# Neighbourhood attention's masks made a stage earlier, and its first row of queries and keys loaded a stage earlier

**Profile.** How to read it: one execution, slowest core, us unless ns; L and a number is a source line. 1 busy time by engine, 2 the same in 40 slices (tenths; PEclk the granted TensorE clock), 3 DMA queues, 4 the chain that set the end, 5 groups by cost and what they waited for, 6 DMA issues and landing times. The chain is left out here.

```text
span 1544.6 us, 31841 instructions
## 1 busy us (share of the span) xinstructions
PE 1392.2 (90%) x10300; PEld 1233.1 (80%) x10300; DVE 1015.6 (66%) x2319; ACT 726.4 (47%) x1920; POOL 368.9 (24%) x522
## 2 busy tenths in 40 slices
PE   3991999999799779999999899997599999999998
PEld 3991777676589569967777699996299999999998
DVE  4651999999789654456651388887256666666664
ACT  3551777777455335444442266663133333333332
POOL 1002222222212164012200245553103222222110
PEclk8995999999889879999999999999799999999999
DMA  6688787787111046025510000000210100200000
GB/s 205 237 313 261 233 269 250 254 263 251 58 55 49 24 163 168 0 74 118 115 30 1 4 1 1 1 0 1 55 56 1 55 11 31 67 10 0 4 29 31
DMA packets 100544, 144.80 MB, mean 94 GB/s; under 512 B 15194, under 2 KB 86170, under 8 KB 98914
## 3 DMA queue, kind: packets, MB, share of 16 engines
q1 hardware_dynamic: 88546, 105.64, 20.8%
q0 software_dynamic: 11904, 37.97, 9.3%
HBM read 97.71 MB, written 44.48 MB: 92 GB/s over the span
## 5 line engine op out<-in xcount | busy, mean ns | idle before, releaser
L2116 ACT ACTIVATE moe_hid<-banks,moe_b 128x384 f32<-128x384 f32 x192 | 111.8, 582 | 268.4 <-PE banks L121 268.4
L749 ACT ACTIVATE na_probs<-banks,na_neg_max 96x252 f32<-96x252 f32 x384 | 176.0, 461 | 81.0 <-DVE na_neg_max L686 70.7
L2157 DVE CAST moe_hid_hi<-moe_hid 128x384 fp32r<-128x384 f32 x192 | 106.5, 555 | 150.4 <-ACT moe_hid L2116 148.8
L686 DVE TENSOR_REDUCE na_neg_max<-banks 96x2 f32<-96x504 f32 x192 | 128.3, 669 | 24.1 <-PE banks L598 24.1
L119 PE MATMUL banks<-moe_y_hi,moe_w_hi 128*128 128x384 f32 x384 | 132.3, 345 | 12.1 <-DVE moe_w_lo L2181 12.0
L2159 DVE TENSOR_TENSOR moe_hid_lo<-moe_hid,moe_hid_hi 128x384 fp32r<-128x384 f32 x192 | 129.4, 674 | 6.7
L119 PE MATMUL banks<-moe_hid_hi,moe_w_hi 128*128 128x384 f32 x384 | 130.2, 339 | 0.0
L120 PE MATMUL banks<-moe_y_lo,moe_w_hi 128*128 128x384 f32 x384 | 129.9, 338 | 0.0
L121 PE MATMUL banks<-moe_y_hi,moe_w_lo 128*128 128x384 f32 x384 | 129.8, 338 | 0.0
L121 PE MATMUL banks<-moe_hid_hi,moe_w_lo 128*128 128x384 f32 x384 | 129.1, 336 | 0.0
L120 PE MATMUL banks<-moe_hid_lo,moe_w_hi 128*128 128x384 f32 x384 | 129.1, 336 | 0.0
(11 more groups left out here) (297 smaller groups left out, 3441.9 us busy)
## 6 DMA issues: line engine op xcount, KB each, us to landing
na_k_w<-k_parts SPq DMA_DIRECT2D x24, 672.0 KB, 7.4
k_w<-k_parts POOLq DMA_DIRECT2D x48, 288.0 KB, 7.7
na_v_w<-v_pad SPq DMA_DIRECT2D x96, 126.0 KB
q_parts<-qkv_qk SPq DMA_DIRECT2D x24, 384.0 KB, 3.3
k_parts<-qkv_qk SPq DMA_DIRECT2D x24, 384.0 KB, 3.8
na_q_w<-q_parts SPq DMA_DIRECT2D x24, 384.0 KB, 6.7
moe_raw_w<-in_w SPq DMA_DIRECT2D x8, 1024.0 KB
na_k_w<-k_parts POOLq DMA_DIRECT2D x12, 672.0 KB, 6.1
```

What stands on the lines that cost most here:

```text
L686: nc.vector.tensor_reduce(neg_max[:, c, 2 * p:2 * p + 2], banks[0:QT, S_BANK + p, 0:2 * KEYS].rearrange("p (e m) -> p e m", e=2), axis=AX. ...
L749: nc.scalar.activation(probs[:, p % 2, e, :], banks[0:QT, S_BANK + p, e * KEYS:(e + 1) * KEYS], ACT.Exp, bias=neg_max[:, c, h:h + 1], accu ...
L2116: nc.scalar.activation(hid[:, m % RAW, :], banks[:, H_BANK + m % 2, 0:GRP], ACT.Gelu, bias=b1[:, n, m:m + 1]).then_inc(h_act, 1)
L2157: nc.vector.tensor_copy(hid_hi[:, m % RING, :], hid[:, m % RAW, :]).then_inc(hid_hi_ready, 1)
```

**Old kernel.**

| what | us |
|---|---|
| median of 3 runs | 1543.52 |
| profiled execution: its own time | 1546.11 |
| profiled execution: span | 1544.6 |
| TensorE busy in it | 1392.2 (90%) |
| first projection starts | 39.91 |
| third stage's first instruction (a DMA issue) | 124.51 |
| third stage's first matmul (line 598) | 150.62 |
| TensorE idle before that matmul | 32.58 |
| VectorE busy from 180 to 200 us | 19.86 |

**Computes.**

```python
x = x + _L0_conv_ref(_gn(x), L0_conv_w_qkv, L0_conv_w_out)
...
def _L0_conv_ref(x, w_qkv, w_out):
    qkv = (x @ w_qkv).reshape(n, h, w, 3, N_HEADS, D_HEAD)
    qkv = jnp.transpose(qkv, (3, 0, 4, 1, 2, 5))
    q, k, v = (qkv[0], qkv[1], qkv[2])
    q = q / jnp.asarray(D_HEAD, q.dtype) ** 0.5
    ih = _nbhd_idx(h, KSIZE)
    iw = _nbhd_idx(w, KSIZE)
    ...
    k_nb = k[:, :, IH, IW, :]
    logits = jnp.einsum('nghwe,nghwabe->nghwab', q, k_nb)
    ...
    attn = jax.nn.softmax(logits, axis=-1).reshape(n, N_HEADS, h, w, KSIZE, KSIZE)
    v_nb = v[:, :, IH, IW, :]
    o = jnp.einsum('nghwab,nghwabe->nghwe', attn, v_nb)
    ...
    return o @ w_out
```

**Patch.** The mask factors are made in the first stage. Their two big products are then used in the second: `bad` is copied there into both slots of the key buffer, and after the first two groups' stores have landed, the first row's queries and keys (and its `hot_rows`) are loaded there too, four transfers on SyncE's queue ahead of the third group's stores and three on GpSimd's. The third stage starts with the second row's loads. The query and key buffers now live across the three stages; to make room, the first layer's weights and some of the second stage's buffers move into a region that is used later (`resid`). Buffer and semaphore declarations of the third stage that only moved are left out below, as is the removed copy of `make_hot`, whose text is the same.

```diff
--- before.py
+++ after.py
@@ -159,6 +159,12 @@
         group_avg = sb("group_avg", [P, P])
+        HOT0, MID = PARTS * DH, 2 * TC
+        hot = sb("hot", [P, 3, TC, QR, QC], F32R)
+        col_bad = sb("col_bad", [P, WR, SIDE], BF16)
...
@@ -179,6 +185,15 @@
                         sp.dma_start(k.wqkv0[:, :, :], k.w_qkv0.rearrange("(j p) n -> p j n", p=P)).then_inc(avg_landed, 16)
                         sp.dma_start(k.wout0[:, :, :], k.w_out0.rearrange("(j p) n -> p j n", p=P)).then_inc(avg_landed, 16)
 
+                sp.dma_start(row_bad[:, :], bass.AP(k.mask_dram.tensor, (MID + 1) * QT * KEYS, [[QC * KEYS, QR], [1, KEYS]]).bitcast(BF16)
+                             ).then_inc(bad_landed, 16)
+                sp.wait_ge(cleared, 1)
+                with nc.allow_non_contiguous_dma(reason="rows of eighteen mask values, once"):
+                    for c in range(TC):
+                        p0 = HOT0 + QR + (c % 2) * QC
+                        sp.dma_start(col_bad[p0:p0 + QC, :, COL0[c]:COL0[c] + WC],
+                                     bass.AP(k.mask_dram.tensor, (MID + c) * QT * KEYS, [[KEYS, QC], [0, WR], [1, WC]]).bitcast(BF16)
+                                     ).then_inc(bad_landed, 16)
                 sp.dma_start(k.w_in[:, :, :], k.w_qkv1.rearrange("(i p) d -> p i d", p=P)).then_inc(k.w1_landed, 16)
                 sp.dma_start(k.w_o[:, :, :], k.w_out1.rearrange("(i p) d -> p i d", p=P)).then_inc(k.w1_landed, 16)
                 with nc.allow_non_contiguous_dma(reason="256 scale and shift values, one to a partition"):
@@ -214,17 +229,48 @@
                         for j in range(CH):
                             last = nc.scalar.copy(k.xT[:, j, bass.ds((SLOTS * i + s) * GRP, GRP)], banks[:, 2 * s + j, 0:GRP])
                         last.then_inc(x_copied, 1)
+                act.wait_ge(bad_landed, 16 * (1 + TC))
+                nc.scalar.copy(k.bad[HOT0:, :, :], col_bad[HOT0:, :, :]).then_inc(cols_set, 1)
+                act.wait_ge(cols_set, 1)
+                rows_of = row_bad[:, :].rearrange("p (r c) -> p r c", c=WC)[:, :, 0:1]
+                nc.scalar.copy(k.bad[HOT0:HOT0 + QR, :, :], rows_of.to_broadcast([QR, WR, SIDE])).then_inc(bad_made, 1)
 
             @block.gpsimd
             def _(pool):
+                nc.gpsimd.memset(col_bad[HOT0:, :, :], 0.0).then_inc(cleared, 1)
+                pool.wait_ge(cleared, 1)
                 nc.gpsimd.memset(neg_half[:, :], -0.5).then_inc(half_ready, 1)
                 nc.gpsimd.memset(k.neg_half[:, :], -0.5).then_inc(half_ready, 1)
+                pool.wait_ge(hot_made, 1)
+                for i in range(TR):
+                    kind = 1 if i % (TR // B) == 0 else 2 if i % (TR // B) == TR // B - 1 else 0
+                    pool.dma_start(k.hot_rows[i].bitcast(F32), hot[HOT0:, kind, :, :, :].rearrange("p c r x -> p (c r x)").bitcast(F32)
+                                   ).then_inc(hot_stored, 16)
                 pool.wait_ge(half_ready, 2)
                 pool.wait_ge(var_ready, 1)
                 nc.gpsimd.tensor_tensor(k.gn_scale[:, :], square[:, :], neg_half[:, :], ALU.pow).then_inc(rstd_ready, 1)
+                pool.wait_ge(hot_stored, 16 * TR)
 
             @block.vector
             def _(dve):
+                def make_hot():
+
+                    for par in range(2):
+                        of_col = k.ident[HOT0:, HOT0 + QR + par * QC:HOT0 + QR + (par + 1) * QC].unsqueeze(1)
+                        for kind, pieces in enumerate((((0, QR, None),), ((0, 3, 3), (3, QR, None)), ((0, 5, None), (5, QR, 4)))):
+                            for r0, r1, to in pieces:
+                                n = r1 - r0
+                                if to is None:
+                                    of_row = k.ident[HOT0:, HOT0 + r0:HOT0 + r1].unsqueeze(2).to_broadcast([P - HOT0, n, QC])
+                                else:
+                                    of_row = k.ident[HOT0:, HOT0 + to:HOT0 + to + 1].unsqueeze(2).to_broadcast([P - HOT0, n, QC])
+                                for c in range(par, TC, 2):
+                                    last = nc.vector.tensor_tensor(hot[HOT0:, kind, c, r0:r1, :], of_col.to_broadcast([P - HOT0, n, QC]), of_row,
+                                                                   ALU.add)
+                    last.then_inc(hot_made, 1)
+
+                dve.wait_ge(const_landed, 16)
+                make_hot()
                 for i in turns(dve, NG // SLOTS, 1):
                     for s in range(SLOTS):
                         wait_apart(dve, k.spare, (x_copied, SLOTS * i + s + 1))
@@ -260,18 +306,31 @@
 
 
 
+def load_window_part(k, eng, i, s, part, landed):
+
+    for of, parts, to, cols in ((k.q_parts, Q_PARTS, k.na_q, GRP), (k.k_parts, K_PARTS, k.na_k, WR * SIDE)):
+        eng.dma_start(to[part:P:PARTS + 1, s, :, :].bitcast(F32),
+                      of[parts[part], :, bass.ds(GRP * i, cols)].rearrange("(h d) n -> d h n", d=DH).bitcast(F32)).then_inc(landed, 16)
+
+
+def load_hot_rows(k, pool, i, s):
+
+    hot0 = PARTS * DH
+    pool.dma_start(k.na_q[PARTS:P:PARTS + 1, s, :, :].bitcast(F32),
+                   k.hot_rows[bass.ds(i, 1), :, :].rearrange("o p n -> p o n").bitcast(F32).to_broadcast([P - hot0, HEADS, GRP])
+                   ).then_inc(k.high_landed[s], 16)
...
 def neighbourhood_qkv(k):
 
 
     nc, banks = k.nc, k.banks
     ctx, sb, sem = stage(k, "qkv0")
     with ctx:
-        xn = sb("xn", [P, 2, CH, GRP])
+        xn, v_sb, zeros = k.xn, k.v_sb, k.zeros
         xn_hi, xn_lo = sb("xn_hi", [P, 2, CH, GRP], F32R), sb("xn_lo", [P, 2, CH, GRP], F32R)
         w_hi, w_lo = sb("w_hi", [P, CH, 3 * D], F32R), sb("w_lo", [P, CH, 3 * D], F32R)
         qk = sb("qk", [P, 2, 2 * CH, 2, GRP], F32R)
...
@@ -299,12 +358,21 @@
 
             return part.rearrange("p (r c x) -> p c r x", c=TC, x=QC)
 
+        def first_row_stored(eng):
+
+            eng.wait_ge(pad_stored, 96)
+            eng.wait_ge(qk_stored[0], 64)
+            eng.wait_ge(qk_stored[1], 64)
+
         with stage_block(k, "qkv0") as block:
             @block.gpsimd
             def _(pool):
                 nc.gpsimd.memset(zeros[:, :], 0.0).then_inc(zero_ready, 1)
                 pool.wait_ge(w_hi_ready, 1)
                 nc.gpsimd.tensor_tensor(w_lo[:, :, :], k.wqkv0[:, :, :], w_hi[:, :, :].bitcast(F32), ALU.subtract).then_inc(w_ready, 1)
+                first_row_stored(pool)
+                load_window_part(k, pool, 0, 0, 2, k.high_landed[0])
+                load_hot_rows(k, pool, 0, 0)
 
             @block.sync
             def _(sp):
@@ -315,6 +383,10 @@
                     for l in range(2):
                         sp.dma_start(k_dram[l, :, r0:r0 + pad].rearrange("(m p) n -> p m n", p=P),
                                      zeros[:, :].rearrange("p (m n) -> p m n", m=CH)).then_inc(pad_stored, 16)
+                for s in range(2):
+                    sp.dma_start(k.na_k[PARTS:P:PARTS + 1, s, :, :].bitcast(F32),
+                                 k.bad[PARTS * DH:, :, :].rearrange("p r c -> p (r c)").bitcast(F32).unsqueeze(1).to_broadcast([P - PARTS * DH, HEADS, WR * SIDE])
+                                 ).then_inc(k.bad_set, 16)
                 for b, i in pairs(sp):
                     for s in range(2):
                         g = 2 * i + s
@@ -326,6 +398,10 @@
                                          qk[:, s, CH:, l, :].bitcast(F32)).then_inc(qk_stored[s], 16)
                         sp.wait_ge(v_out, GT * (g + 1))
                         sp.dma_start(v_view[g], v_sb[:, s, :, :]).then_inc(v_stored[s], 16)
+                    if b == 0 and isinstance(i, int) and i == 0:
+                        first_row_stored(sp)
+                        for part in range(2):
+                            load_window_part(k, sp, 0, 0, part, k.qk_landed[0])
                 sp.wait_ge(pad_stored, 96)
                 for s in range(2):
                     sp.wait_ge(qk_stored[s], 64 * (NG // 2))
...
         with stage_block(k, "na") as block:
             @block.sync
             def _(sp):
                 def load_qk(i, s):
                     wait(sp, qk_done, SPT * (i - 1))
                     for part in range(2):
-                        load_part(sp, i, s, part, k.q_parts, Q_PARTS, q_w, GRP, qk_landed[s])
-                        load_part(sp, i, s, part, k.k_parts, K_PARTS, k_w, WR * SIDE, qk_landed[s])
-
-                sp.dma_start(row_bad[:, :], bass.AP(k.mask_dram.tensor, (MID + 1) * QT * KEYS, [[QC * KEYS, QR], [1, KEYS]]).bitcast(BF16)
-                             ).then_inc(bad_landed, 16)
-                sp.wait_ge(cleared, 1)
-                with nc.allow_non_contiguous_dma(reason="rows of eighteen mask values, once"):
-                    for c in range(TC):
-                        p0 = HOT0 + QR + (c % 2) * QC
-                        sp.dma_start(col_bad[p0:p0 + QC, :, COL0[c]:COL0[c] + WC],
```

(70 more changed lines are left out.)

**Estimate beforehand.** Where the change acts, a hand-over, not any engine's work, was taken to bound the kernel: 26 us less 6.5 less 1 is 18.5 us gain; 1543.5 less 18.5 is 1525 us, 8 times in 10 between 1516 and 1534.

**Outcome.** New time over old: 0.9919, so faster.

Over six runs each, before and after on the same chip, the kernel takes 1534.32 us (1531.74 to 1537.74) against 1547.31 us (1542.22 to 1550.79). The ratio is 0.9919, with a 95% interval of 0.9893 to 0.9945: 12.5 us faster, with 8.5 to 16.6 us inside the interval. The forecast was 1525 us and 18.5 us of gain. The profiled executions differ by 12.8 us (span 1544.6 to 1531.8).

A forecast was written before the change was run, and what follows sets the result against it.

The forecast's parts named there:

- The gap at the turn: Between last projection and attention's first product: of 32.58 us TensorE idle time, 26.1 go and 6.5 stay.
- the stall in the projections: Second stage: the first row's 3.6 MB load burst takes 11.2 us, 4 to 5 hidden, projections stall 6 to 7.
- the first stage: First stage: the hot stores, 0.6 MB, put about 1 us on its image loads.
- the rest of the kernel should keep its time: Everything outside the summed terms: no change in time; the second row is needed only a row's work later.
- The copies of the key mask: Writing the mask's key side, 1.4 MB or 4 us, falls where DMA is at 0.28 and costs nothing.
- its way to end slower: Burst blocks stores longer, second row's loads arrive late: together over 30 us, about 1552 us; slower by over 0.5%: 0.02.

**Why the prediction was wrong.**

The forecast was 1525 us, with 1516 to 1534 as its range, and 18.5 us of gain; measured were 1534.32 us and 12.5 us of gain (ratio 0.9919, 0.9893 to 0.9945). The gap at the turn, the stall in the projections and the first stage came out as forecast; the step that failed is that the rest of the kernel should keep its time.

**The main cause of the gain, as forecast.** TensorE had stood idle for 32.58 us between the last projection and the attention's first product, while masks were made and the first row was loaded. The change cut that to 6.65 us, 25.9 us less against 26.1 forecast. The two parts are not equal: with only the masks moved the gap was 22.74 us and the kernel took 1537.28 us (ratio 0.9942), and with only the queries and keys moved it was 34.29 us and the kernel was slower than before, 1553.28 us (1.0048). The masks were the longest chain, and the row load can pay only once they are out of its way; it then adds about 3 us by medians (1537.28 to 1534.32), which is not clear of the scatter. In the traces it shortens the gap by another 16.1 us, but of these 6.8 come back in the projections (84.13 us against 77.34 with only the masks moved) and 5.6 between the first product and the second output projection (21.51 against 15.88).

**What comes back in the second stage, as forecast.** The step said 6 to 7 us of stall, because 3.6 MB of loads stand ahead of stores that free buffers for only two groups. Measured: the projections took 84.13 instead of 78.13 us, with one wait of 8.6 us of ScalarE for a store. Spreading the same loads over several groups took the stall away (77.95 us), but TensorE then stood idle for 9.63 us at the turn to the third stage, 3 us more. So about half of this cost was the burst's, and the other half came back with this way of spreading. That kernel took 1528.03 us (0.9878, 0.9857 to 0.9898), but in its trace the lead over the whole change is gone by the attention's last output projection (351.89 and 351.98 us after the first projection).

**The copies of the key mask, right in effect, mis-sized.** They were put at 4 us of transfer time in a stretch that was nearly idle. They took 9.8 us to land, at 108 to 188 GB/s with the transfer engines 0.79 to 0.98 busy, and 16.1 us in the kernel before, where they stood in the gap. They cost nothing that can be seen where they now stand: with only the masks moved the projections took 77.34 us, against 78.13 before.

**The first stage, about as forecast.** The first projection came 1.4 us later (1 forecast). In the other kernels that make the masks there it came at 38.56, 39.04 and 39.78 us, in the two without them at 39.91 and 35.78, so this term can't be told from the variation of that stage.

Up to the first product the sum therefore held: it came at 132.06 us, 18.56 us earlier than the 150.62 before.

**The step that failed is "the rest of the kernel should keep its time".** The second row was taken to be needed only a row's work later, and so to be free. The prediction did name this path, the second row's loads beside the first tiles' values, but only in its way to end slower, where it and a longer blocking of the stores were put at over 30 us together; in the sum it stood at nothing. In the kernel before, the first product waited so long that the first tile's values and GpSimd's part of the second row were asked for within the gap, from 131.76 to 142.4 us. Timeline of the kernel before, with the attention's second output projection:

```profile
131.76 1.78 SPq L538 DMA_DIRECT2D na_v_w<-v_pad  x2
133.58 3.68 SPq L540 DMA_DIRECT2D na_x_w<-in_x  x1
...
141.78 0.58 POOL L568 DMA_DIRECT2D na_q_w<-hot_rows  x1
...
167.31 1.10 PE L640 MATMUL banks<-wout,na_o_t 128*96 128x256 f32 x4
```

Now they are asked for when the first product starts (132.06), from 131.88 to 134.4 us. TensorE waits 3.67 us for the first tile's values and residual, and its granted clock stays low for longer. Busy time by stretches of 2 us, of the kernel after:

```profile
136.00:138.00 2.00, 1.70 (x10) 1.35 (x8) 2.00 (x5) 1.89 (x9) 0.00 (x0) 0.50 0.99 355
138.00:140.00 2.00, 0.00 (x0) 0.00 (x0) 0.46 (x1) 0.44 (x2) 0.00 (x0) 0.50 0.62 204
140.00:142.00 2.00, 0.64 (x16) 0.52 (x16) 0.00 (x0) 0.00 (x0) 0.00 (x0) 0.50 0.72 179
...
144.00:146.00 2.00, 2.00 (x24) 1.45 (x24) 1.36 (x4) 1.18 (x6) 0.39 (x1) 0.50 1.08 236
146.00:148.00 2.00, 2.00 (x20) 1.82 (x22) 1.75 (x5) 1.35 (x5) 0.00 (x0) 0.59 1.08 308
148.00:150.00 2.00, 2.00 (x29) 1.62 (x22) 2.00 (x5) 1.56 (x8) 0.00 (x0) 1.00 0.74 272
```

and of the kernel before, with the same work:

```profile
150.00:152.00 2.00, 1.38 (x6) 1.23 (x6) 0.64 (x2) 0.00 (x0) 0.00 (x0) 0.50 0.70 254
...
154.00:156.00 2.00, 2.00 (x13) 1.91 (x11) 2.00 (x5) 1.90 (x9) 0.00 (x0) 0.50 0.48 155
156.00:158.00 2.00, 1.75 (x25) 1.22 (x24) 1.12 (x3) 1.04 (x5) 0.00 (x0) 0.67 0.96 262
```

The last columns are the granted clock, the transfer engines' busy share and their GB/s. TensorE ran at the lower level, 1.2 GHz (0.50), for about 15 us after its first product, and before the change for about 7. The wait came before the clock had risen; with GpSimd's loads for the second row asked for later, and so without the wait, it rose about 6.6 us after the first product (0.50 until 136 us, 1.00 from there on). With the early loads spread out a like wait (3.25 us, ending at 136.25) came after the clock had risen (1.00 from 134 to 136 us), and it fell again, to 0.59 and 0.56 in the two stretches of 2 us from 136 to 140 us. The page "TensorE: Matmul & The Clock Gate" of the Trainium skill says (What's actually happening) that "the default state is throttled, and activity releases the throttle", and the trace agrees: 0.50 over the wait, 1.00 only after renewed work. From the first product to the second output projection it took 21.5 us instead of 16.7. That is 4.8 us, 3.67 of them the wait itself. The rows after it took 1.2 us less in sum, 21.1 us each with up to 0.9 us more in single ones. With the second row's 1.4 MB from GpSimd asked for later, those 21.5 us fell to 16.3, which shows that these bytes were the cause. But TensorE then waited 3.92 us for the second row's keys, that row took 27.5 us instead of 21.1, and the kernel took the same time (1534.80 us). So the loads around the first row are a cost that the long gap had hidden, and asking for a part of them later did not remove it.

**The rest of the difference is not shown to be the change's.** In the profiled execution after, the stages behind the attention, whose code is the same, took 1132.3 us, against 1129.5 before; in the four other kernels they took 1128.7, 1127.9, 1129.2 and 1127.4. The granted clock was 0.89 after and 0.95 before in the first 30 us of one of these stages, where most of the 2.8 us went. By the start of the fourth stage the change is worth 15.6 us in the traces, which lies inside the timed interval of 8.5 to 16.6; the 18.5 forecast do not. The forecast's time was also counted from the median of three runs, 1543.52 us; six runs gave 1547.31, from which the same gain leads to 1528.8 us. The measured time lies 9.3 us above the forecast, and 3.8 of them are this difference of the base.

**What to carry to other kernels.**

A gap in which one engine waits is also the time in which everything behind it is loaded. Before a gap's length is booked as gain, list what lands in it for later work (here the first tile's values and the second row), and ask whether the transfer engines can bring it in the shorter time. When several chains end in one gap, move the longest first: the shorter one alone gave a slower kernel. And put a prefetch into a stage whose transfer engines are nearly full piece by piece, between stores that free buffers, and not as one burst ahead of them: here that took a stall of 6 us away, though 3 us of it came back where the stage ends.

Before a few microseconds in a trace are put down to a change, compare the stretches that it does not touch. From the second to the last output projection of the attention, the kernels before and after took 240.9 and 239.7 us, and the other four 243.2 to 251.2 us, of which only 6.4 us (in the longest) are traced to a cause.

**What the hardware showed that was not expected.**

The copy of the key mask from 32 partitions of SBUF to 32 others, each row repeated for 8 heads, fills the transfer engines at a third to a half of the rate of the other transfers. In the kernel after, the copies' landing time (issue line, count, duration of the issue) and the stretches in which they ran, with little else in flight until the first group's stores at 48.66 us:

```profile
L387 SPq DMA_DIRECT2D na_k<-bad x2: 632/710/788, 39.2 to 40.0; - x2
...
DMA to landing us min/median/max: 8.6/9.8/11.0
```

```profile
40.00:42.00 2.00, 0.72 (x2) 0.75 (x3) 1.92 (x3) 0.05 (x1) 0.32 (x1) 0.50 0.79 110
42.00:44.00 2.00, 2.00 (x8) 2.00 (x8) 0.96 (x1) 1.21 (x2) 0.00 (x0) 0.50 0.89 108
44.00:46.00 2.00, 2.00 (x10) 2.00 (x9) 0.58 (x2) 0.56 (x2) 0.00 (x0) 0.69 0.98 165
46.00:48.00 2.00, 2.00 (x15) 2.00 (x14) 1.09 (x2) 0.92 (x2) 0.00 (x0) 1.00 0.94 188
```

108 to 188 GB/s at a busy share of 0.79 to 0.98, where loads and stores together reached 394 GB/s in the kernel with the early loads spread out. The page "SBUF — State Buffer" of the Trainium skill says (Door 1: The DMA port swizzle) that a transfer's bandwidth depends on how many of SBUF's 16 ports its partitions reach; the source's 32 neighbouring partitions would be a case of that, but no run here tells this from the repeated reading of the source.
